# Edge tiles of 127 edges and a carry row, with one mask product per tile, in a four-layer graph kernel

### Which function is being tuned?

```python
def gat_conv(x, src, dst, W, a_src, a_dst, bias):        # twice in layer 0; H = 4, C = 256
    h = (x @ W).reshape(n, H, C)
    e = leaky_relu(al_s[src] + al_d[dst], 0.2)
    w = exp(e - segment_max(e, dst, n)[dst])
    alpha = w / segment_sum(w, dst, n)[dst]
    return segment_sum(h[src] * alpha[:, :, None], dst, n).reshape(n, H * C) + bias
...
agg = segment_sum((h @ weight)[src] * edge_weight[:, None], dst, n)          # layer 1
agg = segment_sum(edge.reshape(E, -1), idx_i, n)                             # layer 2
out = segment_sum(relu(concat([x[src], x[tgt]]) @ W.T + b), src, n)          # layer 3
```

### Which lines change?

A tile now holds 127 edges in partitions 1 to 127, and partition 0 is a carry row: it has the key of the tile before's last edge, and the sum of that node so far is copied into row 0 of the messages before the product. One mask with one comparison then serves the tile, and one product gives the sums. In the attention layers the weight goes into the gathered rows in place of the mask: ScalarE writes the weighted rows rounded (`src_hi`), VectorE the rest (`src_lo`), and two products per 512 columns add both. Ranks become places by a division by 127 on VectorE, the table gets its carry rows by a further transfer, and the rows of keys are written by the sync queue from on-chip memory, no longer by GpSimd's queue from the table.

```diff
 preparation, GpSimd
-                for rec_in, row_out in ((rec_d, row_d), (rec_s, row_s)):
-                    pool.dma_start(row_out[1:EP + 1], rec_in[0:EP, 0:1].rearrange("a b -> (a b)"),
-                                   allow_slow_non_contiguous=True).then_inc(rows_out, 16)
+                    heads = [rec_in[n:n + EP + P].rearrange("(t p) k -> p t k", p=P)[0] for n in range(2)]
+                    pool.dma_start(heads[0], heads[1]).then_inc(headed[o], 16)
...
 preparation, sync queue
+                sp.wait_ge(first_set, 1)
+                for o, (rec_in, row_out) in enumerate(((rec_d, row_d), (rec_s, row_s))):
+                    last_keys = by_place(rec_in[P - 1:P - 1 + EP])[0:1, :, 0:1].rearrange("p t k -> p (t k)")
+                    sp.dma_start(in_row(row_out)[1:P, :], srt[o][1:P, :, 0],
+                                   allow_slow_non_contiguous=True).then_inc(rows_out, 16)
+                    sp.dma_start(in_row(row_out)[0:1, :], last_keys, allow_slow_non_contiguous=True).then_inc(rows_out, 16)
+                sp.dma_start(in_row(scan_row[1:EP + 1]), srt[0][:, :, 0],
+                               allow_slow_non_contiguous=True).then_inc(rows_out, 16)
...
 attention, TensorE: add_up
-        for hd in range(H):
-            cols = slice(hd * C, (hd + 1) * C)
-            pe.matmul(h.sum_ps[:, cols], m[:, hd, :], h.h_src[t % RING][:, cols],
-                      start=(hd % 2 == 0), stop=False, skip_group_check=True)
-        pe.matmul(h.misc_ps[:, 0:H], m[:, H, :], self.weights(t, 0), start=True, stop=False)
-        pe.matmul(h.misc_ps[:, 0:H], m[:, H + 1, :], prev[:, HC:HC + H], start=False, stop=True)
         for n in range(2):
-            last = pe.matmul(h.sum_ps[:, n * 512:(n + 1) * 512], m[:, H + 1, :], prev[:, n * 512:(n + 1) * 512],
-                             start=False, stop=True, skip_group_check=True)
+            cols = slice(n * 512, (n + 1) * 512)
+            pe.matmul(h.sum_ps[:, cols], h.mask[q][:, :], h.src_hi[q][:, cols], start=True, stop=False)
+            pe.matmul(h.sum_ps[:, cols], h.mask[q][:, :], h.src_lo[q][:, cols], start=False, stop=True)
+        pe.matmul(h.misc_ps[:, 0:H], h.mask[q][:, :].bitcast(F32), self.weights(t, 0),
+                  start=True, stop=True).then_inc(self.summed, 1)
...
 attention, ScalarE: round_src (new), copy_sums
+        for hd in range(H):
+            cols = slice(hd * C, (hd + 1) * C)
+            last = act.activation(h.src_hi[q][:, cols], h.h_src[t % RING][:, cols], ACT.Copy,
+                                  scale=self.weights(t, 0)[:, hd:hd + 1])
+        last.then_inc(self.src_hi, 1)
...
+        if t + 1 < ET:
+
+            act.wait_ge(self.src_lo, t + 2)
+            act.activation(self.weights(t + 1, 0)[0:1, :], h.misc_ps[0:1, 0:H], ACT.Copy)
+            act.activation(h.src_hi[1 - q][0:1, :], h.sum_ps[0:1, :], ACT.Copy).then_inc(self.carry_hi, 1)
...
 attention, VectorE: split_src, split_carry (new)
+            last = dve.scalar_tensor_tensor(h.src_lo[q][:, cols], h.h_src[t % RING][:, cols],
+                                            self.weights(t, 0)[:, hd:hd + 1],
+                                            h.src_hi[q][:, cols].bitcast(F32), ALU.mult, ALU.subtract)
...
+        dve.tensor_tensor(h.src_lo[q][0:1, :], h.sums[1 - q][0:1, 0:HC], h.src_hi[q][0:1, :].bitcast(F32),
+                          ALU.subtract).then_inc(self.carry_lo, 1)
...
 attention, order of the halves on ScalarE and VectorE
                 def before(e, at, h):
+                    if h + 1 in at:
+                        e.round_src(act, at[h + 1])
                     if h - 1 in at:
                         e.scale_own(act, at[h - 1])
...
+                    if h in at and at[h]:
+                        e.split_carry(dve, at[h])
+                    if h + 1 in at:
+                        e.masks(dve, at[h + 1])
+                        e.split_src(dve, at[h + 1])
                     if h - 1 in at:
                         e.shares(dve, at[h - 1])
-                    if h in at and at[h] + 1 < ET:
-                        e.masks(dve, at[h] + 1)
-                    if h - 1 in at:
                         e.finish(dve, at[h - 1])
...
 convolution, equivariant and last stage (here the equivariant one; the others alike)
-                    pe.matmul(sum_ps[:, :], mask[:, 0, :], msg[:, :], start=True, stop=False)
-                    pe.matmul(sum_ps[:, :], mask[:, 1, :], sums[(s + 1) % 2][:, :], start=False, stop=True).then_inc(summed, 1)
+                    pe.wait_ge(carried, t + 1)
+                    pe.matmul(sum_ps[:, :], mask[:, :], msg[:, :], start=True, stop=True).then_inc(summed, 1)
...
+                def carry(i, s):
+                    t = RING * i + s
+                    act.wait_ge(msg_done, 3 * t + 4)
+                    act.wait_ge(summed, t + 1)
+                    act.activation(msg[0:1, :], sum_ps[0:1, :], ACT.Copy).then_inc(carried, 1)
...
-                    dve.tensor_scalar(mask[:, 0, :], row, keys[:, bass.ds(t + 1, 1)], None, ALU.is_equal)
-                    dve.tensor_scalar(mask[:, 1, :], row, keys[:, bass.ds(t, 1)], last_row[:, 0:1],
-                                      ALU.is_equal, ALU.mult).then_inc(masks_done, 1)
+                    dve.tensor_scalar(mask[:, :], row, keys[:, bass.ds(t, 1)], None, ALU.is_equal).then_inc(masks_done, 1)
```

More of the change, by code:

```diff
@@ L52 @@
 ENDS = A_TILES + ET
+IN_TILE = P - 1
+ROUNDER = 1.5 * 2 ** 23
 SBUF_FIRST, SBUF_END = 16512, 229376
@@ L126, in dense_and_prep @@
         rank = sb("rank", [P, 2, ET])
+        in_tiles = sb("in_tiles", [P, 2, ET])
+        full = sb("full", [P, 2, ET])
+        place = sb("place", [P, 2, ET])
         rank_i = sb("rank_i", [P, 2, ET], I32)
@@ L204, in dense_and_prep @@
         scattered = [sem(f"prep_scattered{o}") for o in range(2)]
+        headed = [sem(f"prep_headed{o}") for o in range(2)]
         sorted_in = sem("prep_sorted_in")
         rows_out = sem("prep_rows_out")
+        first_set = sem("prep_first_set")
         scat_done = sem("prep_scat_done")
@@ L227, in dense_and_prep @@
         CONST = 8
+        by_place = lambda rows: rows.rearrange("(t p) k -> p t k", p=P)
+        in_row = lambda row: row.rearrange("(t p) -> p t", p=P)
         def first(i):
@@ L323, in _ @@
                     pool.dma_start(map_out.rearrange("(p k) o -> p (k o)", p=P), zero[:, 0:NT // P]).then_inc(zeroed, 16)
[L324 to L328, removed]
+                pool.dma_start(scan_row[0:1].rearrange("(a b) -> a b", a=1), ends[0:1, 0, 0:1]).then_inc(zeroed, 16)
+                pool.dma_start(scan_row[EP + 1:EP + 2].rearrange("(a b) -> a b", a=1), ends[0:1, 1, 0:1]).then_inc(zeroed, 16)
+                pool.wait_ge(zeroed, 16 * 4)
                 pool.wait_ge(ranked, 2)
@@ L634, in _ @@
                 settle()
+                step(dve.tensor_scalar(in_tiles[:, :, :], rank[:, :, :], 1 / IN_TILE, (1 - IN_TILE // 2 - 1) / IN_TILE,
+                                       ALU.mult, ALU.add))
+                settle()
+                step(dve.tensor_scalar(in_tiles[:, :, :], in_tiles[:, :, :], ROUNDER, None, ALU.add))
+                settle()
+                step(dve.tensor_scalar(full[:, :, :], in_tiles[:, :, :], -ROUNDER, 1.0, ALU.add, ALU.add))
+                settle()
+                step(dve.tensor_tensor(place[:, :, :], rank[:, :, :], full[:, :, :], ALU.add))
+                settle()
                 for o in range(2):
@@ L660, in use_factors @@
                     last.then_inc(u_done, 1)
-                dve.wait_ge(sorted_in, 64)
+                dve.wait_ge(sorted_in, 16 * 6)
                 settle()
+                step(dve.memset(head[:, 0, 1:ET, 4:5], 1.0))
+                settle()
+                for o in range(2):
+                    step(dve.tensor_copy(srt[o][0:1, 1:ET, :], head[:, o, 1:ET, :]))
+                settle()
+                dve.sem_inc(first_set, 1)
                 for o in range(2):
@@ L668, in _ @@
                     step(dve.tensor_tensor(off[:, o, :], key, dump[:, :], ALU.subtract))
+                settle()
+                step(dve.memset(is_last[0:1, :, :], 0.0))
                 settle()
@@ L695, in _ @@
                 dve.tensor_copy(si[:, :, S_OUT], scat_i[:, 1, :])
-                dve.tensor_copy(si[:, :, S_EDGE], srt[1][:, :, 3])
+                step(dve.tensor_copy(si[:, :, S_EDGE], srt[1][:, :, 3]))
+                settle()
+                for table in (out_d, out_s):
+                    step(dve.memset(table[0:1, 0:1, KEY:KEY + 1], -5.0))
                 for n in range(2):
@@ L781, with __init__ @@
 class EdgeSums:
-    def __init__(self, sem, name, hold, h_rows, rows, al_rows, row_d, bounce, src, dst):
-        self.hold, self.h_rows, self.al_rows, self.row_d, self.bounce = hold, h_rows, al_rows, row_d, bounce
+    def __init__(self, sem, name, hold, h_rows, rows, al_rows, scan_row, row_d, bounce, src, dst):
```

(116 more changed lines are left out.)

122 lines of the change are left out of this document (52 added, 70 removed).

### Where does the old version spend its time?

How to read it: one execution, slowest core, us unless ns; L and a number is a source line. 1 busy time by engine, 2 the same in 40 slices (tenths; PEclk the granted TensorE clock), 3 DMA queues, 4 the chain that set the end, 5 groups by cost and what they waited for, 6 DMA issues and landing times. The chain is left out here.

```text
span 2935.7 us, 35707 instructions
## 1 busy us (share of the span) xinstructions
PE 2545.2 (87%) x11306; PEld 1987.4 (68%) x11306; DVE 1580.0 (54%) x4824; ACT 1003.1 (34%) x1823; POOL 1013.6 (35%) x1007
## 2 busy tenths in 40 slices
PE   6968864977999987899799999999999959586597
PEld 5746652855877765688587788887888845365475
DVE  6735642743656422244155422488888848555475
ACT  5911100211243311122134432355554424354143
POOL 1064165024122336502422201256554444351232
PEclk9978885987999998899899999999999979787699
DMA  5334332541366412122147633356644436443421
GB/s 178 137 66 107 131 117 67 174 140 60 125 199 223 162 65 67 66 87 74 61 164 228 220 130 110 140 194 205 207 170 161 158 122 219 153 126 129 129 96 65
DMA packets 179493, 398.47 MB, mean 136 GB/s; under 512 B 52506, under 2 KB 81413, under 8 KB 178405
## 3 DMA queue, kind: packets, MB, share of 16 engines
q1 hardware_dynamic: 113792, 211.80, 20.8%
q0 software_dynamic: 65552, 184.85, 20.5%
HBM read 226.17 MB, written 170.41 MB: 135 GB/s over the span
## 5 line engine op out<-in xcount | busy, mean ns | idle before, releaser
L1434 PE MATMUL g_h_ps<-held_w_hi,g_x_hi 128*128 128x512 f32 x1264 | 534.8, 423 | 20.9 <-issue 17.7
L1436 PE MATMUL g_h_ps<-held_w_hi,g_x_lo 128*128 128x512 f32 x1264 | 504.8, 399 | 19.3 <-issue 18.8
L1435 PE MATMUL g_h_ps<-held_w_lo,g_x_hi 128*128 128x512 f32 x1264 | 503.2, 398 | 14.5 <-issue 13.9
L1469 ACT ACTIVATE g_act_t<-g_t_ps,g_b_col 128x256 f32<-128x256 f32 (+1 forms) x640 | 259.9, 467 | 429.1 <-PE g_t_ps L1408 347.4
L564 DVE CUSTOM_DVE_ANT_0 g_prod<-g_h_sb,g_a_rows 128x256 f32<-128x256 f32 x632 | 224.7, 421 | 248.6 <-ACT g_h_sb L462 200.0
L397 PE MATMUL g_h_ps<-g_w_hi,g_x_hi 128*128 128x512 f32 x616 | 251.1, 408 | 81.5 <-issue 45.0
L1553 DVE CAST g_x_hi<-g_act_t 128x512 fp32r<-128x512 f32 (+1 forms) x320 | 161.7, 505 | 264.1 <-ACT g_act_t L1469 221.3
L1434 PEld LDWEIGHTS g_h_ps<-held_w_hi,g_x_hi 128*128 128x128 f32 x1264 | 243.8, 193 | 81.8 <-issue 35.7
L1436 PEld LDWEIGHTS g_h_ps<-held_w_hi,g_x_lo 128*128 128x128 f32 x1264 | 242.9, 192 | 77.9 <-issue 25.6
L1435 PEld LDWEIGHTS g_h_ps<-held_w_lo,g_x_hi 128*128 128x128 f32 x1264 | 244.1, 193 | 72.3 <-issue 28.8
L1482 ACT ACTIVATE g_h_sb<-g_h_ps 128x512 f32<-128x512 f32 x158 | 94.5, 598 | 547.3 <-PE g_h_ps L1436 357.8
(11 more groups left out here) (402 smaller groups left out, 4472.3 us busy)
## 6 DMA issues: line engine op xcount, KB each, us to landing
h<-g_h_sb SPq DMA_DIRECT2D x158, 512.0 KB
g_x_in<-h SPq DMA_DIRECT2D x59, 512.0 KB
g_x_in<-in_dram SPq DMA_DIRECT2D x40, 512.0 KB
h<-g_rows SPq DMA_DIRECT2D x40, 512.0 KB, 3.3
x<-fc_x SPq DMA_DIRECT2D x20, 512.0 KB
x<-conv_x SPq DMA_DIRECT2D x20, 512.0 KB
x<-painn_normed SPq DMA_DIRECT2D x20, 512.0 KB
g_w_raw<-in_dram SPq DMA_DIRECT2D x12, 512.0 KB, 4.6
```

The lines of the kernel that those rows point to most:

```text
L1434: pe.matmul(out, xh, wh, start=(k == 0), stop=False)
L1435: pe.matmul(out, xh, wl, start=False, stop=False)
L1436: last = pe.matmul(out, xl, wh, start=False, stop=(k == KC - 1))
L1469: last = act.activation(act_t[:, k, 0:width], t_ps[f % 2][:, c, 0:width], ACT.Relu, bias=b_col[:, m // GM, k:k + 1])
```

### What were the times without the change?

| what | value |
|---|---|
| median of three runs | 2941.37 us (2935.11 to 2942.43) |
| the profiled execution's own time, its span | 2937.5 us, 2935.7 us |
| busy share of TensorE, VectorE, ScalarE, GpSimd | 87%, 54%, 34%, 35% |
| mean granted TensorE clock | 0.916 of full speed |
| first attention layer's sums, 811 to 930 us: TensorE, VectorE, ScalarE busy | 119.00, 73.62, 50.17 us |
| second attention layer's sums, 1590 to 1715 us: the same | 125.00, 57.49, 53.11 us |
| convolution stage, 2400 to 2530 us: the same | 110.72, 103.77, 47.92 us |
| equivariant stage, 2530 to 2720 us: the same; clock | 126.57, 86.98, 80.78 us; 0.77 |
| last stage, 2720 to 2936 us: the same; clock | 173.32, 126.28, 66.12 us; 0.87 |

### What did the forecast say?

Attention, bound by TensorE before, was to become bound by a ScalarE-VectorE chain. Terms 10 - 17 - 5 + 12 + 6 = +6 us, plus a little clock risk, gave 2950 us, range 2900 to 3000.

### What happened to the run time?

Slower: a run takes 4.3% more time than it did.

The changed kernel takes 3062.53 us (median of nine runs, 3052.24 to 3079.2) against 2937.86 us for the kernel before (ten runs, 2926.9 to 2945.22): ratio 1.0432, 95% interval 1.0409 to 1.0456. The profiled execution took 3076.9 us with a span of 3075.2 us, so it is some 14 us longer than the median.

A forecast was written before the change was run, and what follows sets the result against it.

The forecast's parts named there:

- four terms of the sum: Whole kernel: preparation +6 us, attention layers +10 us, equivariant stage +12 us, last stage -17 us.
- Preparation, forecast +6 us: Preparation: another transfer hop, and scattered 4-byte rows sent through the queue of the row loads, cost +6 us.
- Attention, forecast +10 us: Attention layers: ScalarE and VectorE passing each tile back and forth in program order set the period, +10 us.
- the 100 us: Attention: cheaper sums offer TensorE some 2.5 us for each of 40 tiles, near 100 us, not expected to arrive.
- ReLU was put at 0.9 us a tile: Attention cycle: ReLU of the next rows takes 0.9 us on average in each tile's chain.
- the forecast 9.5 to 10.3 us: Attention layers: the ScalarE and VectorE chain closes at this time a tile, against about 9.9 us before.
- the listed terms: Attention, per tile: copy 1.03, carry about as long, rounding 1.71, lo 1.68, shares 0.6, scaling 1.71, eviction 0.6, ReLU 0.9 us.
- The risk: Attention layers: an idler TensorE may be granted a lower clock, costing more than +10 us; a little more in the sum.
- Equivariant stage, forecast +12 us: Equivariant stage: carry queues behind ScalarE's 0.48 us copy, ahead of the sum; only a 1.26 us product goes; +0.6 a tile.
- Last stage, forecast -17 us: Last stage: bound by TensorE, it loses one 0.86 us product per tile, -17 us.
- Convolution, forecast -5 us: Convolution: it loses one mask on a busy VectorE, about -5 us.
- The strongest case against the forecast: Attention: ScalarE and VectorE overlap better, TensorE stays the bound, half of 100 us arrives, near 2875 us; faster had 0.33.

### Why was the prediction wrong?

The forecast was 2950 us (2900 to 3000), little changed, with slower held the likeliest; the measured time is 3062.53 us, 125 us or 4.3% above the kernel before. The failed step is the size of four terms of the sum. Preparation was put at +6 us and cost 67.6 us; attention was put at +10 us and cost 40.5 us, because the cycle of ScalarE and VectorE left out the load of the keys and had ReLU too small; the equivariant stage was put at +12 us and cost 35.6 us; and the 17 us that the last stage was to give back came as 4.0 us.

The main cause of the slower time has two parts. The largest added stretch is preparation, 67.6 of the 139.5 us between the profiled executions: behind two writes of 127 partitions of 4-byte keys the next issues on the sync queue took 30.39 and 29.40 us, and the row loads behind them left TensorE idle for 66.8 us. The largest lever is the attention layers, where TensorE gave up its place as the bound to a chain between ScalarE and VectorE in program order: they took 40.5 us more although their sums on TensorE are three times shorter, and another order of the same operations alone took 107.5 us off the kernel.

- **Preparation, forecast +6 us, measured +67.6.** This step failed. It counted the extra hop and the move of the scattered pieces to the queue of the row loads, and no time for the pieces themselves on that queue. Writing the same pieces as 112 and 15 partitions gave 48 us back (3014.64 us) with the issue behind each write down from 30 us to 1 us. The rest, 17.0 us in that profile and 31.1 us in the one that has this and three new orders together, is still there with the pieces ahead of the row loads; whether it is their place in the queue, no run separated. The Trainium skill, DMA: Bandwidth & Descriptors, in the section on why a DMA increments its semaphore by 16, says that a transfer runs on the largest number of engines up to 16 that divides the slowest dimension of both its sides, and that 127 partitions run on one. The trace agrees, as an estimate, for it does not name the engines: the DMA share, which adds up the time of packets, was 0.12 in the stall and 1.90 while such pieces went out in writes of 112, 15 and 128 partitions, a factor of 16.
- **Attention, forecast +10 us, measured +40.5.** The path was right: TensorE would not get the 100 us, and copy, carry, rounding, lo part, shares, scaling, eviction and ReLU in turn would set the period. Two of its terms were not. The row of keys was left out: its load was issued behind the store of a finished tile, and as the lo part now stands behind the mask, VectorE's wait for it (24.4 us in the first layer) lies inside the chain. With that load issued first and nothing else changed the two layers were 46.8 us shorter (3000.14 us). ReLU was put at 0.9 us a tile, 3.6 us in every fourth; after the change a period with ReLU was 6.3 and 6.8 us longer than the others in the two layers (15.7 against 9.4 and 15.8 against 9.0 us), where it had been 2.0 us longer before. TensorE stood up to 11.2 us at a time there, as ReLU waits on ScalarE behind the scaling, which waits for VectorE. The 44.2 us that these ten periods grew are more than the whole 40.5 us. That the average with the early load, 9.9 and 9.5 us, falls into the forecast 9.5 to 10.3 us is in part luck: it is made of 8.1 and 7.8 us without ReLU and 14.7 and 14.4 us with it. Nor was +10 us the middle of that range: the listed terms add up to 9.3 us, the rest being crossings, and 9.5 to 10.3 against 9.9 us is -16 to +16 us over 40 tiles.
- **TensorE's clock.** The risk was named but given no more than a few microseconds. In the attention layers the granted clock fell from 1.00 to 0.86, in the equivariant stage from 0.87 to 0.65, with about 1.1 us of idle time before 13 of its 20 sums and 11.0 us in all before the other seven. What the clock alone cost was not measured.
- **Equivariant stage, forecast +12 us, measured +35.6.** The carry behind ScalarE's copies was the right wait, and it was mis-sized: TensorE's wait before the sums grew from 6.1 to 25.4 us. With the carry ahead of those copies it was 4.3 us and the kernel took 3043.67 us, 18.9 us less. The other 16 us were not separated from the clock: with the order of the change the stage ran from 142.0 us at 0.79 to 172.1 us at 0.60 in four profiles, at nearly the same wait. Why one execution is granted more than another is open.
- **Last stage, forecast -17 us, measured -4.0.** The step that failed is that a stage bound by TensorE gains what TensorE loses. After the change TensorE waits for VectorE's lo part (7.2 us) and ScalarE's carry (1.7 us), where it had no wait before; the other 4 us of the missing 13 are not accounted for. This is read from the trace alone; no run tested it.
- **Convolution, forecast -5 us, measured +2.0** between its first sum and the next stage's. No run looked at it, and why the 5 us did not come is open.

The strongest case against the forecast, half of the 100 us arriving, would have ended near 2887 us by the forecast's own terms (-50 - 17 - 5 + 12 + 6), not near 2875. With the split writes, the carry and the keys moved ahead and the new order of the attention operations together the kernel took 2891.66 us, 1.9% under the kernel before (interval 1.4 to 2.3%). So the idea of the change was not at fault: the one product per tile does pay, once the writes are not of 127 partitions, the rows of keys are loaded early and the added operations stand in another order. No run gave the kernel before an earlier load of the keys; as TensorE waited for nothing in its attention stretch (811 to 930 us), little is to be expected of that.

### What carries over to other kernels?

When work moves from a saturated engine to two idle ones that pass it back and forth, write down the cycle in program order, each load that gates it included, before counting the saving; here one new order on the two engines was worth 107 us. Count the rare step at its full length and not as an average: ReLU in every fourth tile held the loss of both attention layers. A tile height such as 127 also reaches the transfers: look at how long a transfer of that shape takes, and what waits behind it on its queue. And before a saved product is counted in full, look for what TensorE will wait for next: 17 us less work in the last stage made it 4.0 us shorter.

### What did the runs show of the hardware?

- Behind a write of 127 partitions by 20 elements of 4 bytes (10 KB) the next issue on its queue took 30.39 us, at a DMA share of 0.12. As 112 and 15 partitions the two issues took 4.79 us together and the next one 0.83 us, and with a write of 128 partitions behind them the share reached 1.90 (360 to 368 us), 16 times as much.
- After 66.8 us of idle time in preparation TensorE started at the lower of its two clock levels: the granted clock was 0.50 from 380 to 440 us, and the first product after it, at 442.65, took 0.79 us and the next ones 0.63 us, where 0.39 us is the median.
- A 1x1,024 activation takes as long as a 128x1,024 one (1.00 and 1.01 us), and the 1x1,024 subtraction on VectorE takes 1.21 us where one of 128x1,024 took 1.23 us (at 441.29, in preparation): a single carry row costs a full pass.
